# Beginning a transfer of context values seven quads earlier in a fused decoder layer

### Which function is being tuned?

```python
# x: (16, 128, 256); ctx: (16, 128, 256)
x = x + latent_attention(layernorm(x))       # 32 heads, causal softmax, low-rank q and kv
k = layernorm(x)                             # the wkv recurrence over 128 steps, values from ctx
for t in range(128):
    q  = max(pp, u + k[t]);  e1, e2 = exp(pp - q), exp(u + k[t] - q)
    y[t] = (e1 * aa + e2 * ctx[t]) / (e1 * bb + e2)
    q2 = max(pp + w, k[t]);  e1b, e2b = exp(pp + w - q2), exp(k[t] - q2)
    aa, bb, pp = e1b * aa + e2b * ctx[t], e1b * bb + e2b, q2
x = x + y
x = x + moe(layernorm(x))                    # 8 experts of 176, top 2, and a shared one of 704
```

### What was edited?

In the synchronization engine's queue, the wait for wave 0's end and the transfer for wave 1 stand at quad 19 of the last body (`WAVE_STARTS[0]` is 11) in place of quad 26 (`BQ` is 32, `LEAD` 6). In each quad up to 25 they follow two half-swaps of the queries taken in that quad. Nothing else is changed.

```diff
                     if last and k % 2 and STAGES <= (k + 1) // 2 < EARLY_END:
                         load_piece((k + 1) // 2)
-                    if last and k == BQ - LEAD:
+                    if last and k == WAVE_STARTS[0] + 8:
                         sp.wait_ge(wkv_done, 1)
                         load_v_wave(1)
                     if last and k == BQ - 5:
```

### What did one profiled run look like?

How to read it: one execution, slowest core, us unless ns; L and a number is a source line. 1 busy time by engine, 2 the same in 40 slices (tenths; PEclk the granted TensorE clock), 3 DMA queues, 4 the chain that set the end, 5 groups by cost and what they waited for, 6 DMA issues and landing times. The chain is left out here.

```text
span 1137.2 us, 16798 instructions
## 1 busy us (share of the span) xinstructions
PE 1031.2 (91%) x5372; PEld 768.4 (68%) x5372; DVE 681.5 (60%) x1235; ACT 510.6 (45%) x1631; POOL 512.8 (45%) x444
## 2 busy tenths in 40 slices
PE   6997799999999989999999895777898988998997
PEld 3656467777777767777777664556676766776785
DVE  1346466766767666776667976466657565657322
ACT  1221155555555555555666453454434343544221
POOL 0111355555445554555567645345535253434232
PEclk8886699999999999999999997899899999999999
DMA  5001121122211221112232000112000000000000
GB/s 195 1 1 38 33 56 51 33 62 63 74 34 33 62 62 52 52 33 61 71 82 68 24 24 25 38 42 72 1 12 17 10 1 28 10 1 1 20 1 18
DMA packets 32208, 44.35 MB, mean 39 GB/s; under 512 B 6825, under 2 KB 19433, under 8 KB 32105
## 3 DMA queue, kind: packets, MB, share of 16 engines
q1 hardware_dynamic: 32123, 43.28, 13.5%
HBM read 24.38 MB, written 2.10 MB: 23 GB/s over the span
## 5 line engine op out<-in xcount | busy, mean ns | idle before, releaser
L516 POOL TENSOR_TENSOR p<-p,pinv 128x512 f32<-128x512 f32 x128 | 133.0, 1039 | 248.8 <-DVE pinv L720 248.6
L990 ACT ACTIVATE p<-ps,nmax 128x128 f32<-128x128 f32 x512 | 180.8, 366 | 107.4 <-DVE nmax L713 105.1
L511 POOL TENSOR_TENSOR qa<-qa,qs 128x512 f32<-128x512 f32 x128 | 163.6, 1278 | 33.3 <-DMA qs<-qt 33.2
L597 POOL TENSOR_TENSOR actl<-act_t,acth 128x512 fp32r<-128x512 f32 (+1 forms) x68 | 88.5, 1302 | 170.8 <-ACT acth L1106 170.7
L1115 PEld LDWEIGHTS ps<-ka,qa 128*128 128x128 f32 x1024 | 138.4, 196 | 3.6
L1115 PE MATMUL ps<-ka,qa 128*128 128x128 f32 x1024 | 137.0, 278 | 0.0
L704 DVE TENSOR_TENSOR qa<-ps,rope 128x512 f32<-128x512 f32 x128 | 87.7, 685 | 77.5 <-PE ps L1115 77.2
L1004 ACT ACTIVATE oTh<-ps 128x256 fp32r<-128x256 f32 x128 | 49.1, 383 | 165.3 <-PE ps L1115 165.3
L1106 ACT ACTIVATE acth<-act_t 128x512 fp32r<-128x512 f32 (+1 forms) x68 | 43.0, 632 | 171.6 <-DVE act_t L922 171.4
L1115 PE MATMUL ps<-hh,wfh 128*128 128x512 f32 (+1 forms) x272 | 113.7, 418 | 0.8 <-DVE x L732 0.8
L1115 PE MATMUL ps<-hh,wfl 128*128 128x512 f32 (+1 forms) x272 | 110.0, 404 | 0.0
(11 more groups left out here) (167 smaller groups left out, 2048.0 us busy)
## 6 DMA issues: line engine op xcount, KB each, us to landing
qs<-qt SPq DMA_DIRECT2D x256, 64.0 KB, 2.0
raw_m<-in_head SPq DMA_DIRECT2D x8, 896.0 KB, 5.6
raw_v<-in_head SPq DMA_DIRECT2D x8, 640.0 KB, 4.4
stage<-in_wgu SPq DMA_DIRECT2D x32, 128.0 KB, 2.4
x<-in_xT SPq DMA_DIRECT2D x4, 512.0 KB, 6.2
v<-in_ctx SPq DMA_DIRECT2D x8, 256.0 KB, 3.5
stage<-in_wd SPq DMA_DIRECT2D x16, 128.0 KB, 2.4
out<-x SPq DMA_DIRECT2D x4, 512.0 KB, 3.3
```

The source lines that it names most:

```text
L511: pool.tensor_tensor(query, query, qs[:, m % 2, :], ALU.subtract).then_inc(q_set, 1)
L516: pool.tensor_tensor(p[:, m % 2, :, :], p[:, m % 2, :, :], pinv[:, m % 2, :].unsqueeze(2).to_broadcast([128, HG, S]), ALU.mult).then_inc(s ...
L597: pool.tensor_tensor(actl[0:w, f % 3, :], act_t[0:w, f % 2, :], f32(acth[0:w, f % 3, :]), ALU.subtract).then_inc(actl_set, 1)
L990: last = act.activation(p[:, m % 2, hd, :], bank(S_BANK + m % 2)[:, hd * S:hd * S + S], ACT.Exp, bias=nmax[:, m % 2, hd:hd + 1], accum_out ...
```

### How fast was the old version?

| | before |
|---|---|
| median of 3 runs | 1142.53 us (1139.11 to 1143.26) |
| profiled execution, its time | 1138.96 us |
| its span | 1137.2 us |
| TensorE busy in the span | 1031.2 us, 91% |
| VectorE, ScalarE, GpSimd busy | 681.5, 510.6, 512.8 us |
| transfers of `v` | 8 of 256 KB, median 3.5 us from issue to landing |
| transfer of `v` for wave 1 issued | at 690.86 us |
| GpSimd's first product with `v`, waiting for the transfer | 9.3 us, once in the span |
| VectorE in the stretch: a wave's reciprocal, its scan | 1.76, 1.23 us |
| GpSimd in the stretch: rotary part, the two later products of a wave | 1.27, 1.18 and 1.19 us |

### What happened to the run time?

The kernel now needs 0.51% less time.

| | before | after |
|---|---|---|
| median of 8 runs | 1142.65 us (1139.11 to 1143.36) | 1136.47 us (1133.34 to 1137.18) |
| ratio, 95% interval | | 0.9949 [0.9934, 0.9963] |
| span of the profiled execution | 1137.2 us | 1135.3 us |

A forecast was written before the change was run, and what follows sets the result against it. TensorE was taken to bound the kernel, though standing still within one quad for unscaled probabilities; 8.4 + 3.0 - 2.0 gave at most 9.4 us saved, taken as 9.2, hence 1133.3 us, range 1130.0 to 1137.0.

The forecast's parts named there:

- The main cause: Last attention body: GpSimd's 9.31 us wait for the late transfer delays scaling; ending it removes TensorE's whole 8.41 us wait.
- The wait that comes back: Two quads on, a reciprocal, a scan and GpSimd's later products fall between urgent scalings: about 2 us of TensorE waiting returns.
- up to 3.0 us: Behind the wait, TensorE's 7.0 us of work at clock 0.57 would take 4.0 at full clock, saving up to 3.0.
- The forecast's own rival: Wave's VectorE and GpSimd work paces quads 25 to 28; only 3 us left, 1139.5 us; chance within 0.5%: 0.11.

### Why the forecast held, and which term was wrong

**The main cause was right.** The measured 1136.47 us lie inside the range of 1130.0 to 1137.0, near its upper end, with 6.2 us saved where 9.2 were forecast. The kernel had TensorE stand still for 8.41 us because GpSimd, which scales the probabilities, waited 9.31 us for the context values ahead of that scaling. With the transfer begun seven quads earlier the wait for it is gone, TensorE's wait at this place is 2.02 us, the quad takes 7.19 us in place of 15.10, and the kernel is 6.2 us faster, 1136.47 for 1142.65. The wait's 8.41 us were even a little short as its price: in the profile TensorE ran that quad at a clock of 0.74, and in a kernel with the transfer as late (and the wave's reciprocals cut short) it ran it at full clock, waited 9.91 us, and the quad took 15.08, no less. What counted was only that the long wait in GpSimd's queue ended: begun at quad 23, four quads later than in the change, the transfer gave the same time (1137.01 us), and so did one begun at quad 24 with 3.55 us of waiting left (1136.80 us), where GpSimd came so late that the collision told of next was gone. With the transfer left late and only the two products that need it moved behind the scaling, 3.6 us of the gain came by the order of the queue alone (1139.99 for 1143.58 us).

**The wait that comes back: right in size by luck, wrong in place and cause.** The forecast let about 2 us come back two quads on, from the wave's own work. 2.02 us came back, but in the very quad, from a collision: the values now being there in time, GpSimd's two products run while VectorE does a scan and a product, both with two operands in SBUF, and these take 2.21 and 1.60 us in place of 1.22 and 0.70. The inverted sums come behind them, and GpSimd, done with its products, waits 1.58 us for the sums before it can scale. The forecast had taken the time of the sums from a profile in which GpSimd stood still beside VectorE. The Trainium skill states the rule (SBUF — State Buffer, section "Who interferes with whom"): VectorE and GpSimd share a pair of ports under an exclusive lock, and a VectorE instruction with two SBUF inputs contends with a GpSimd instruction that reads SBUF. The traces agree in both directions: whichever started first kept its length (a GpSimd product its 1.19 us, in the kernel before a scan its 1.23), and the other, of some 1.2 us alone, ended 1.06 to 1.10 us behind it, and the product of 0.70 us alone 0.56 behind it; a VectorE reciprocal with no SBUF operand lasted 1.76 us with or without GpSimd beside it. Moving the products one quad on took the two instructions back to 1.23 and 0.70 us and the kernel, measured twice, to 0.9910 and 0.9908 of the time before, against 0.9949 and 0.9952 with the products in their place. The profile of before had shown it all along, in wave 0: its values were early, its scan took 1.62 us and its product 1.58, and TensorE waited 3.16 us. The forecast read wave 1 alone.

**The step that failed: "up to 3.0 us" back from the clock.** Behind the long wait TensorE ran 7.0 us at a clock of 0.57, and the forecast took the excess over full clock as gain. Those quads, 25 to 27, took 10.46 us before the change and 10.73 after it, in one profile at a clock of 0.68 and in another at 1.00. At full clock TensorE merely waits for VectorE and GpSimd, who carry the wave's two reciprocals, a scan and two products there: VectorE was busy for 4.83 us of the stretch before and for 9.46 and 9.88 in the two profiles after. With the reciprocals cut to one column of each sequence the stretch fell to 9.15 us at full clock and the time to 0.9913 of before. One of the reciprocals and the scan had lain in the long wait, where they cost nothing; once that was gone, they stood in the open. The forecast's own rival, that the wave's work on these engines paces the quads behind and leaves only 3 us, was right about these quads and wrong about the wait. So the clock's 3.0 us measured as nothing: these quads became 0.3 us longer, and the quad before them 7.9 shorter.

**What stays open.** Filling the long wait of the kernel before with matmuls, up to its last 3.81 us, did not raise the clock behind it (0.57 again, and 1143.32 us); what a wait filled to its end would do wasn't measured. 7.9 less 0.3 is 7.6 us, and 6.2 were timed (4.2 to 7.5 by the interval of the ratio). In the profiled pair the difference lies at the second statistics: the clock there was 0.69 after and 1.00 before, and from there to the expert layers it took 22.86 us in place of 21.19. But that low stretch isn't the change's doing by itself: of the 14 profiles of this study it stands in two of the four with the late transfer, and in five of the ten with the transfer begun at quad 24 or before. Whether it comes more often with the change wasn't settled, nor why moving the two products gained 0.4% and not only the collision's 1.9 us (0.17%). In all three profiles with the products moved and the transfer early the clock at the second statistics was 1.00, which would be 1.4 us more, but three are too few to call it their doing.

### What carries over to other kernels?

When a wait goes, price what was hidden under it before counting the clock or anything else behind it: the stretch that follows is paced by whoever had used the wait to catch up. Look for a stage of the same kernel that already has what the change will bring (here the wave before, with its values early): its rows show the collisions to come. And in a queue that works in order a wait also holds up whatever urgent work stands behind it; moving the waiting instruction behind the urgent one is worth a trial beside ending the wait.

### What was not expected of the hardware?

TensorE fell to the lower of its two clock levels (1.2 and 2.4 GHz) also where it had only stood still for short times: behind a wait of 1.37 us at the second statistics its matmuls of 512 columns took 0.63 us in place of 0.40 in seven of 14 profiles (in two of them only from the fourth or fifth matmul on), and stayed at 0.40 in the other seven, with the same wait. Where low stretches fall changes from one execution of a program to the next (quads 25 to 27 ran at a granted clock of 0.68 in one profile of the changed kernel and at 1.00 in the other), so that one profile of each kernel can show a clock term of a microsecond or two that the change has nothing to do with.
